# Next step's scores ahead of the values in three attention layers, and a different split of the query projection in one

### What is the reference?

```python
# block 2: 32 key heads, position bias, mask
score = jnp.einsum('bqhd,bkhd->bhqk', h_q, h_k) + position_bias[None]
score = jax.nn.softmax(jnp.where(m, score, -jnp.inf), axis=-1)
attn = jnp.einsum('bhqk,bkhd->bqhd', score, h_v)
out = hidden_states + attn @ w_out.T
...
# block 3: 8 key heads, queries and keys normalised per head
q = rmsnorm(q, q_norm_w)
k = rmsnorm(k, k_norm_w)
scores = jnp.einsum('bhqd,bhkd->bhqk', q, k) * scale + attention_mask
out = jnp.einsum('bhqk,bhkd->bhqd', softmax(scores), v)   # then @ o_proj_w.T
...
# block 4: 4 key heads, keys and values over context and x (256 long)
scores = jnp.einsum('bqhgd,bkhd->bhgqk', q, k) * scale
out = jnp.einsum('bhgqk,bkhd->bqhgd', softmax(scores), v) # then @ Wo
```

### What does the change do?

In layers 2, 3 and 4 the scores of step k+1 are issued at the end of step k, ahead of the values of k-1, and no longer at the start of step k+1; only step 0 still begins with its own scores. In layer 3 the query projection of a step, four contraction tiles long, is cut 2, 1, 1 where it was cut 1, 2, 1. The four output products of a step stand between those parts: the first two now come behind two contraction tiles, the last two behind three, as before.

```diff
@@ Attention.parts, layer 3
         if self.name == "L2":
             ahead = [("q", 0, 0, KT)] if i == 0 else []
-            return ahead + [("q", 1 - t, 0, 1), ("q", 1 - t, 1, KT - 2), ("q", 1 - t, KT - 1, 1)]
+            return ahead + [("q", 1 - t, 0, 2), ("q", 1 - t, 2, 1), ("q", 1 - t, KT - 1, 1)]
@@
         KEY_LAG = 3
+        SCORES_FIRST = (1, 2, 3)
@@ TensorE, attention(n), step(k, it)
-                    if k < L.NU:
+                    if k < L.NU and (k == 0 or n not in SCORES_FIRST):
                         scores(k, it)
@@
                     if L.has_O(k) and not (n in (1, 2) and (L.parts(k) or n == 2 and L.sums_head(k))):
                         output(k - L.lag_o, it)
+                    if k + 1 < L.NU and n in SCORES_FIRST:
+                        scores(k + 1, it)
                     if L.has_V(k):
                         values(k - L.lag_v, it)
```

### Where does the old version spend its time?

How to read it: one execution, slowest core, us unless ns; L and a number is a source line. 1 busy time by engine, 2 the same in 40 slices (tenths; PEclk the granted TensorE clock), 3 DMA queues, 4 the chain that set the end, 5 groups by cost and what they waited for, 6 DMA issues and landing times.

```text
span 2786.9 us, 45264 instructions
## 1 busy us (share of the span) xinstructions
PE 2692.4 (97%) x14736; PEld 2269.1 (81%) x14736; DVE 1778.8 (64%) x3503; ACT 1114.9 (40%) x3080; POOL 827.4 (30%) x707
## 2 busy tenths in 40 slices
PE   6997999999999999899999999999999999999998
PEld 5885788888888887777888888778878888888887
DVE  5756646446446446677998999845453666666667
ACT  3541333333333333125666666521123444444442
POOL 4002334324324324143232323245533222222210
PEclk9998999999999999999999999999999999999999
DMA  5001111101101101011111111112211110001000
GB/s 148 16 5 63 38 31 54 38 26 53 41 23 53 45 23 50 27 44 38 35 30 34 30 34 31 30 47 56 57 46 42 31 27 28 28 27 31 28 5 31
DMA packets 59789, 106.01 MB, mean 38 GB/s; under 512 B 7184, under 2 KB 11536, under 8 KB 59536
## 3 DMA queue, kind: packets, MB, share of 16 engines
q1 hardware_dynamic: 56448, 96.49, 12.4%
q10 hardware_dynamic: 3216, 7.81, 0.8%
HBM read 100.09 MB, written 2.10 MB: 37 GB/s over the span
## 4 chain that ended last, share of the span: by engine, by line
PE 92%; DVE 5%; ACT 1%; issue 1%; POOL 1%; DMA 0%; ACTq 0%; DVEq 0%; POOLq 0%
PE four L629 51%; PE outp L629 25%; PE value L629 9%; PE turned L987 4%; PE turned L751 1%; DVE stats L1648 1%; PE turned L676 0%; DVE x L1909 0%; DVE xt_lo L1677 0%; PE value L676 0%; DMA raw<-in_stream 0%; DVE probs L1672 0%; DVE x L2121 0%; PE turned L629 0%; POOL w_lo L604 0%
## 5 line engine op out<-in xcount | busy, mean ns | idle before, releaser
L600 POOL TENSOR_TENSOR w_hi<-raw,zero 128x512 fp32r<-128x512 f32 x347 | 371.5, 1071 | 1811.7 <-PE four L629 619.7
L1909 DVE SCALAR_TENSOR_TENSOR x<-outp,g_inv,x 128x512 f32<-128x512 f32 x768 | 548.5, 747 | 337.1 <-PE outp L629 336.5
L604 POOL TENSOR_TENSOR w_lo<-raw,w_hi 128x512 fp32r<-128x512 f32 x352 | 454.3, 1291 | 31.5 <-ACT w_hi L1268 4.3
L629 PE MATMUL four<-xt_hi,w_lo 128*128 128x512 f32 x1024 | 429.7, 420 | 5.4 <-DVE xt_lo L1677 4.7
L629 PE MATMUL four<-xt_hi,w_hi 128*128 128x512 f32 x1024 | 404.8, 395 | 0.0
L629 PE MATMUL four<-xt_lo,w_hi 128*128 128x512 f32 x1024 | 403.4, 394 | 0.0
L629 PE MATMUL outp<-w_hi,a_lo 128*128 128x512 f32 x800 | 327.7, 410 | 17.1 <-DVE a_lo L2008 7.6
L629 PE MATMUL outp<-w_hi,a_hi 128*128 128x512 f32 x800 | 317.2, 396 | 0.0
L629 PE MATMUL outp<-w_lo,a_hi 128*128 128x512 f32 x800 | 317.0, 396 | 0.0
L1475 ACT ACTIVATE probs<-probs,top 128x128 f32<-128x128 f32 x512 | 199.6, 391 | 211.5 <-DVE top L1953 126.3
L1268 ACT ACTIVATE pT<-turned 128x512 f32<-128x512 f32 x320 | 192.4, 601 | 203.5 <-PE turned L987 145.6
(11 more groups left out here) (285 smaller groups left out, 4900.1 us busy)
## 6 DMA issues: line engine op xcount, KB each, us to landing
raw<-in_stream SPq DMA_DIRECT2D x352, 256.0 KB, 2.6
ctx_raw<-in_ctx_t ACTq DMA_DIRECT2D x4, 512.0 KB, 6.2
x<-in_x_in ACTq DMA_DIRECT2D x2, 1024.0 KB, 10.7
kz<-kT SPq DMA_DIRECT2D x32, 64.0 KB, 2.7
pb<-in_position_bias ACTq DMA_DIRECT2D x1, 2048.0 KB, 8.1
out<-x SPq DMA_DIRECT2D x8, 256.0 KB, 2.0
qw<-in_qweight ACTq DMA_DIRECT2D x1, 768.0 KB, 3.9
ln_w<-in_ln_weight ACTq DMA_DIRECT2D x1, 256.0 KB, 2.8
```

The costliest lines, as they stand in the source:

```text
L600: pool.tensor_tensor(w_hi[:, k, :], raw[:, k % RAW, :], zero[:, :].to_broadcast([P, D]), ALU.add)\
L604: pool.tensor_tensor(w_lo[:, k, :], raw[:, k % RAW, :], f32(w_hi[:, k, :]), ALU.subtract)\
L629: m = pe.matmul(out_, l, r, start=start, stop=stop, skip_group_check=True)
L1909: dve.scalar_tensor_tensor(out=x[:, b, :], in0=O[no_f(k) % 2][:, :], scalar=scale, in1=x[:, b, :], op0=ALU.mult, op1=ALU.add)\
```

### What were the times without the change?

| what | value |
| --- | --- |
| time, median of 3 | 2787.57 us (2781.22 to 2788.7) |
| profiled execution: time, span | 2788.8 us, 2786.9 us |
| busy: TensorE, VectorE, ScalarE, GpSimd | 2692.4, 1778.8, 1114.9, 827.4 us |
| 340 to 1220 us, mostly layer 2 | TensorE 867.12, VectorE 471.34, ScalarE 285.32 us |
| 1290 to 1790 us, mostly layer 3 | TensorE 490.14, VectorE 452.52, ScalarE 304.21 us |
| 2130 to 2735 us, mostly layer 4 | TensorE 604.74, VectorE 389.20, ScalarE 276.68 us |
| granted TensorE clock, mean | 0.988 |

### Did it help?

The kernel now needs 0.85% more time.

The changed kernel takes 2809.91 us (2807.52 to 2812.47), the kernel before 2786.45 us beside it: a ratio of 1.0085, 95% interval 1.0073 to 1.0098, or 23 us more. The profiled executions have spans of 2805.6 and 2786.9 us, 18.7 us apart.

What follows compares the result with a forecast made beforehand. TensorE was taken to bound the kernel, busy for 2692.4 of 2786.9 us. From 2787.6 us, layer 4 takes off 8, layer 3 adds 15 and layer 2 nothing, rounded down to 2793 us, range 2770 to 2811.

Steps and rivals of the forecast that it cites:

- layer 4: Layer 4: scores behind output products remove a switch, 127 steps of 0.084 us, 10.7 us; net 8 us less.
- layer 3: Layer 3: later values delay a_hi and a_lo; odd steps lose 23 us, even steps gain 8; net 15 us more.
- each odd step: Layer 3: a_hi and a_lo come later, so each of 31 odd steps grows by about 0.75 us, 23 us.
- each even one: Layer 3: the first output product's wait for a_lo goes; 0.25 us on each of 31 even steps, 8 us back.
- The cut of the query projection: Layer 3, even steps: two query pieces ahead remove the first output product's wait for a_lo, seen 33 times.
- late key splits: Layer 4: VectorE's key splits may arrive late for a few earlier scores and give back about 3 us.
- Layer 2: Layer 2: 10 us of TensorE work per step and as many switches as before, so no change.
- the rounding down of the sum: Whole kernel: 2787.6 - 8 + 15 rounded down to 2793 us for slack the forecast did not see.

### Why was the prediction right on the sign and the range, and wrong on layer 4?

The kernel became 23 us slower, from 2786.45 to 2809.91 us. I had forecast 2793 us, with a range from 2770 to 2811. That the time lies in the range is partly luck: it is 1 us from its upper end, and the loss of 23 us is four times the 5.4 us that the forecast had. A time slower by over 0.3% had a chance of 0.40, less than the other two together.

**The main cause is layer 3, and it was named before the run.** With the scores ahead of the values, the values end 0.89 us later, and VectorE, whose program has `a_lo` before everything else of the next step, stands still until ScalarE has written `a_hi`: 1.02 us in front of an odd step where it was 0.22. The squares of the queries (for their norm), the mask, the maximum and the first add behind it all come later, and TensorE waits 0.56 us for that add before its third output product. Moving the scores in layer 3 alone, with the query projection cut as before, cost 30.1 us in layer 3's stretch of 492.6 us, and 33 us of the whole kernel (2820.05 us). That most of it acts through VectorE is shown by the run in which two VectorE operations were moved into the pause and TensorE's program was not touched: 10.8 us of the stretch came back (507.4 to 496.6), and the kernel took 2796.29 us. The Trainium skill says in "PSUM — Partial Sum Buffer", section "Engine vs sequencer instructions", that the queues of ScalarE and VectorE are strictly first in, first out; the trace agrees: VectorE stands still for 1.02 us in front of `a_lo`, though the squares that come next in its program could have run, as they did in that pause when they were moved ahead of it.

**The sizes of the two steps.** I put 0.75 us on each odd step and 0.25 us back on each even one. In the two traces the odd step shown grew by 0.80 us (8.14 to 8.94) and the even one shrank by 0.22 (8.20 to 7.98). Over the 60 steps from the third to the 62nd, the odd ones add 23.6 us (23 were forecast) and the even ones take off 6.0 (8 were forecast): 17.7 us more. The sum for layer 3 was 15 us, and its stretch grew by 14.8, but that they are so close is luck: the first two steps happened to be some 2 us longer in the trace of the kernel before than in that of a kernel with the same layer 3 (489.7 us for the whole stretch, so 17.7 less than the changed kernel's 507.4).

**The cut of the query projection** was expected to remove the first product's wait for `a_lo` in even steps. It does: the cut alone took the kernel to 2776.76 us, 10 us faster, and that wait from 19.4 to 4.3 us. In the full change its 15 us (507.4 us with it, 522.7 without) stand against 29 us of the order (478.3 us without it, 507.4 with it).

**Layer 4 is the step that failed.** I read the first score matmul's 366 ns, against 282, as 0.084 us lost at every switch from fp32 to fp32r matmuls, 10.7 us in all, and forecast 8 us less. With the order changed in layer 4 alone, the slow half of the records was gone and the kernel was 5.4 us slower (2792.51 against 2787.15 us). From the last output matmul to the next query matmul it took 2.18 us before and 2.19 us after: the long record had started 0.08 us early. The other half of that step, late key splits, was seen in kind: 2.4 us in 6 waits of weight loads for `k_lo`, which made six steps longer by 1.35 us in all, where 3 were put down. The late `a_lo` was missed: in the last four steps, which have no query projection to cover it, the first output product waits for it, and they are 2.95 us longer. The Trainium skill, "Perfetto Trace Analysis", section "Tensor Engine Instruction (MATMUL, LD_WEIGHTS)", says that a matmul's record starts with the reading of its data and ends at an estimated time. By that a longer record need not be a later end, and the trace agrees: 84 ns of duration came off, and the spacing stayed.

**Layer 2** was expected not to change, and its 64 steps took 806.1 us before and 806.6 after.

**The sum.** 14.8 us of layer 3 and 4.9 us of layer 4 make 19.7 us, for 18.7 between the profiled spans. The timed medians are 23.5 us apart, as the profiled execution of the kernel before took longer than its median (2788.8 us for 2786.45) and that of the changed kernel less (2807.52, where the median is 2809.91). With the 17.7 us of layer 3's steps, 4.9 of layer 4 and 0.5 of layer 2 it is 23.1 us. My 2793 us were 17 below the time: 13 of that are layer 4 (8 less forecast, 5 more measured), near 3 are layer 3 (17.7 for 15), and 1.6 are the rounding down of the sum.

**What stays open.** Taking 0.68 us of VectorE's work out of each step of layer 3, in both kernels, left 8.5 of the 14.8 us, since it only brings the first add back to the point where it just meets the third product. With two VectorE operations moved into the pause, layer 3's stretch still was 4.0 us longer than the 492.6 of the kernel before, and its first output product waited for `a_lo`, 8.0 us in 30 times. The two tests that act on VectorE alone show that its chain carries most of layer 3's loss, but neither takes all of it away; a kernel that pulls `a_lo`'s wait out of the way without delaying the first product was not tried, and so it isn't shown that nothing else has a part in the rest. The moved order in layer 2 alone was not run either.

### What carries over to other kernels?

Before moving work on the engine that is busy all the time, look at what the other engines' fixed programs wait for first: pulling one group forward pushes another back, and VectorE, busy for 452.5 of 500 us in layer 3, had no room for a pause of 1 us at the wrong point. Judge a change of order by start-to-start times across the whole group it moves, and not by the duration of one matmul record. And when a change has several parts, run them apart: here the new cut alone gave 10 us, and the moved scores cost 33 in layer 3 alone and 5 in layer 4 alone.

### What did the runs show of the hardware that was not expected?

In layer 4 the first fp32r matmul after the fp32 ones is recorded as 366 ns instead of 282 at no cost in time: it starts 0.81 us after the start of eight value matmuls whose next neighbour otherwise starts 0.89 us after, and the spacing of the whole group stays the same within 0.01 us (2.18 and 2.19 us).
